# The first modulation weights between the halves of x, and a first projection in passes by operand

## The edit

The load of the first modulation weights is issued between the two halves of x. TensorE turns the tokens of the first batch entry, then computes the modulation, then turns those of the second. The first projection runs all its products with the high part of the weights before those with the low part, and waits for the low part only ahead of the latter. ScalarE casts the high part of the first q and k weights after it has written its half of h, where it did so ahead of the modulation. VectorE's program is unchanged: it takes the statistics of both halves before it normalises the first.

```diff
-            for t in range(2):
-                rows = slice(t * QT, (t + 1) * QT)
-                sp.dma_start(x_sb[:, rows, :], x_tok[:, rows, :]).then_inc(x_loaded[t], 16)
+            sp.dma_start(x_sb[:, 0:QT, :], x_tok[:, 0:QT, :]).then_inc(x_loaded[0], 16)
             sp.dma_start(w_first[:], mod_first).then_inc(mod_first_loaded, 16)
+            sp.dma_start(x_sb[:, QT:2 * QT, :], x_tok[:, QT:2 * QT, :]).then_inc(x_loaded[1], 16)
...
-            def turn_tokens():
+            def turn_tokens(b):
                 pe.wait_ge(ident_ready, 1)
-                for t in range(NB * QT):
+                for t in range(b * QT, (b + 1) * QT):
                     pe.wait_ge(xn_ready, t + 1)
...
-                pe.wait_ge(w_lo_ready, AT["qk", 0] + 1)
-                for k in (1, 0):
-                    pe.wait_ge(h_hi_ready[k], 1)
-                    for b in range(NB):
-                        for t in range(2):
-                            for part in (qk_hi, qk_lo):
+                pe.wait_ge(w_hi_ready, AT["qk", 0] + 1)
+                for part in (qk_hi, qk_lo):
+                    if part is qk_lo:
+                        pe.wait_ge(w_lo_ready, AT["qk", 0] + 1)
+                    for k in (1, 0):
+                        if part is qk_hi:
+                            pe.wait_ge(h_hi_ready[k], 1)
+                        for b in range(NB):
+                            for t in range(2):
                                 nc.tensor.matmul(pair_bank(0, b)[:, t], part[:, 0, w[t * KT + k]], h_hi[:, k, b * S:(b + 1) * S],
...
             warm_up(16)
-            turn_tokens()
+            turn_tokens(0)
             pe.wait_ge(silu_ready_c, 1)
             pe.wait_ge(mod_first_loaded, 16)
             modulation(0, w_first, range(2 * KT))
+            turn_tokens(1)
             warm_up(5)
             project_first()
...
             nc.scalar.activation(silu_c[:], c_chan_sb[:], ACT.Silu).then_inc(silu_ready_c, 1)
-            split_hi(("qk", 0))
             act.wait_ge(mod_ready, 1)
...
             modulate(0, h_hi_by_k, h_hi_ready)
+            split_hi(("qk", 0))
             act.wait_ge(h_hi_ready[1], 1)
             modulate(1, xnT, h32_ready)
```

## The program it belongs to

```python
mod = (_silu(c) @ wmod).reshape(16, 6, 1, 256)
sa, ca, ga, sb, cb, gb = (mod[:, n] for n in range(6))   # shift, scale, gate, twice
...
h = _layernorm(x) * (1 + ca) + sa            # x is [16, 256, 256] float32
qkv = einsum('bsh,hf->bsf', h, w_qkv)        # 16 heads of 128
scores = q @ k.T / sqrt(128); probs = softmax(scores)
values = einsum('bhqk,bhkd->bhkd', probs, v) # v weighted by the column sums of probs
x = x + ga * (values @ w_o)
h = _layernorm(x) * (1 + cb) + sb
x = x + gb * ffn(h)                          # mixture of 8 low-rank experts, top 2
```

## Baseline

| | |
|---|---|
| time, median of 3 runs | 257.44 us (257.19 to 258.11) |
| profiled execution, time | 257.98 us |
| span of its slowest core (core 6) | 256.2 us |
| spans of the eight cores | 252.4 to 256.2 us |
| granted TensorE clock, mean by core | 0.985 to 0.999 |
| PE busy in the span | 245.2 us (96%) |
| VectorE, ScalarE, GpSimd busy | 67%, 58%, 55% |
| DMA in slices 1 to 4 of 40 (6.4 us each) | 149, 306, 292, 313 GB/s |
| PEclk in slices 1 to 4 | 0.9, 0.9, 0.7, 0.9 |

### Its profile

How to read it: one execution, slowest core, us unless ns; L and a number is a source line. 1 busy time by engine, 2 the same in 40 slices (tenths; PEclk the granted TensorE clock), 3 DMA queues, 4 the chain that set the end, 5 groups by cost and what they waited for, 6 DMA issues and landing times. The chain is left out here.

```text
span 256.2 us, 5358 instructions; the slowest of 8 cores (252.4 to 256.2 us)
## 1 busy us (share of the span) xinstructions
PE 245.2 (96%) x1942; PEld 238.7 (93%) x1942; DVE 172.8 (67%) x391; ACT 148.7 (58%) x395; POOL 140.7 (55%) x152
## 2 busy tenths in 40 slices
PE   7899999999999999999999998969999999999994
PEld 7799999999999999999999998969999899999993
DVE  3355788878877678879977876496746684333364
ACT  2258788888888667767485682923455233222231
POOL 3225598888884625525344439868647834333320
PEclk9979999999999999999999999997999999999999
DMA  6998224365470000220200002041200001000001
GB/s 149 306 292 313 90 91 156 90 160 168 118 205 10 0 1 3 82 84 1 84 0 0 4 0 74 12 130 43 75 3 0 0 3 41 4 0 4 1 0 41
DMA packets 5786, 18.17 MB, mean 71 GB/s; under 512 B 896, under 2 KB 1408, under 8 KB 5632
## 3 DMA queue, kind: packets, MB, share of 16 engines
q1 hardware_dynamic: 5616, 17.84, 22.9%
q10 hardware_dynamic: 144, 0.00, 0.0%
HBM read 17.31 MB, written 0.52 MB: 70 GB/s over the span
## 5 line engine op out<-in xcount | busy, mean ns | idle before, releaser
L1392 POOL TENSOR_TENSOR wsum_lo<-wsum,wsum_hi 128x256 fp32r<-128x256 f32 (+1 forms) x24 | 22.2, 927 | 38.2 <-ACT wsum_hi L860 38.2
L1072 DVE TENSOR_REDUCE negmax<-ps_s 128x2 f32<-128x512 f32 x32 | 21.9, 688 | 15.5 <-PE ps_s L137 15.4
L1383 POOL TENSOR_TENSOR qk_lo<-raw_chunk,qk_hi 128x512 fp32r<-128x512 f32 x16 | 20.7, 1294 | 11.9 <-ACT qk_hi L820 11.9
L1415 POOL TENSOR_TENSOR first_weighted<-glu,weightT 128x256 f32<-128x256 f32 x14 | 11.3, 809 | 28.8 <-DVE glu L1199 28.8
L860 ACT CAST wsum_hi<-wsum 128x256 fp32r<-128x256 f32 (+1 forms) x24 | 11.5, 478 | 23.2 <-DVE wsum L1087 23.2
L843 ACT ACTIVATE probs<-ps_s,negmax 128x256 f32<-128x256 f32 x48 | 22.5, 473 | 3.4 <-DVE negmax L1072 3.4
L1383 POOL TENSOR_TENSOR vo_lo<-raw_chunk,vo_hi 128x512 fp32r<-128x512 f32 x16 | 20.7, 1296 | 5.8 <-ACT vo_hi L820 5.8
L1383 POOL TENSOR_TENSOR late_lo<-raw_chunk,late_hi 128x512 fp32r<-128x512 f32 x16 | 21.9, 1389 | 0.0
L904 ACT CAST v_hi<-second_weighted 128x256 fp32r<-128x256 f32 x14 | 5.7, 406 | 24.9 <-POOL second_weighted L1415 23.6
L1204 DVE TENSOR_TENSOR v_lo<-second_weighted,v_hi 128x256 fp32r<-128x256 f32 x14 | 9.4, 671 | 15.8 <-ACT v_hi L904 15.8
L135 PE MATMUL ps_o<-values_hi,vo_hi 128*128 128x256 f32 x64 | 18.4, 287 | 0.3 <-POOL values_lo L1396 0.3
(11 more groups left out here) (290 smaller groups left out, 1025.9 us busy)
## 6 DMA issues: line engine op xcount, KB each, us to landing
raw_chunk<-heads SPq DMA_DIRECT2D x15, 512.0 KB, 5.5
raw_chunk<-ffn SPq DMA_DIRECT2D x12, 512.0 KB, 4.2
mod_rest_sb<-mod_rest SPq DMA_DIRECT2D x1, 1024.0 KB, 11.8
x_sb<-x_tok SPq DMA_DIRECT2D x2, 256.0 KB, 3.3
mod_first_sb<-mod_first SPq DMA_DIRECT2D x1, 512.0 KB, 8.0
raw_chunk<-heads SPq DMA_DIRECT2D x2, 256.0 KB, 8.3
x2T<-x_chan SPq DMA_DIRECT2D x1, 512.0 KB, 13.2
yT<-y_out SPq DMA_DIRECT2D x4, 128.0 KB, 1.8
```

The source lines that it names most:

```text
L1072: nc.vector.tensor_reduce(negmax[:, j * QT:(j + 1) * QT], ps_s[j][:].rearrange("p (q s) -> p q s", q=QT), AX.X, ALU.max, negate=True).then ...
L1383: nc.gpsimd.tensor_tensor(lo, source, hi.bitcast(F32), ALU.subtract).then_inc(w_lo_ready, 1)
L1392: nc.gpsimd.tensor_tensor(wsum_lo[:, columns(i)], flat[:, columns(i)], wsum_hi[:, columns(i)].bitcast(F32), ALU.subtract).then_inc(wsum_lo ...
L1415: nc.gpsimd.tensor_tensor(target[:], glu[k][:], weightT[b][:, k, :], ALU.mult).then_inc(weighted[k], 1)
```

## Expected

The prediction took the start of the first projection, behind the loads, to set the end: 257.44 + 2.6 (late h) + 0.5 (cast) - 0.5 (clock and earlier landing) = 260.0 us, range 257.3 to 262.0 us.

## On the chip

New time over old: 1.017, so slower.

The changed kernel took 262.67 us (median of 4 runs, 262.13 to 263.5) where the kernel before took 257.77 us beside it: a ratio of 1.017, with a 95% interval of 1.0134 to 1.0207. By the medians it is slower by 4.9 us, by the ratio by 4.4 us: clearly more than the forecast 260.0 us, and outside its range of 257.3 to 262.0 us.

What follows compares the result with a forecast made beforehand.

Steps and rivals of the forecast that it cites:

- The start of the first projection sets the end: TensorE is busy nearly without a break from the first projection, so moving its start, 13.10 us, moves the end about equally.
- The second half of x lands near 9.6 us, where the weights landed: Loads: with 512 KB put ahead of it, that half lands near 9.6 us; its statistics started at 4.96 us before.
- The opposite case: Loads: second half of x lands by about 6.5 us, modulation done in time, clock drop disappears: about 255.8 us; chance of faster 0.13.
- The first half waits too, and h is written 2.6 us later: VectorE takes the second half's statistics before normalising the first, delaying TensorE's modulation: h near 14.6 us, 2.6 us later.
- The clock can go either way; 0.5 us were taken off for it and for an earlier landing: TensorE's clock: up to some 1.5 us comes back if the drop moves elsewhere, or more is lost; counted as -0.5 us.
- the case in which the modulation falls into the low clock: TensorE's modulation also runs at the low clock after longer idling: more time is lost, with no size given.
- The cast behind h costs 0.5 us: ScalarE's 0.62 us cast of the first weights now stands between its half of h and the first product: about 0.5 us more.
- The passes by operand repay nothing: First projection: the low part is hidden behind the first eight products, gaining nothing, since it was there in time before.

## Review

### Why the prediction was right in direction and wrong in size

The main cause of the 4.9 us is the place of the second half of x behind 512 KB of modulation weights, together with VectorE's program, which takes that half's statistics before it normalises the first half. On the slowest core the late half costs about 1.9 us by the wait itself and 1.8 to 1.9 us net by the low clock at which TensorE ran after idling for it; 0.5 us more stand between h and the first product. With the load order alone put back the changed kernel took 258.53 us (ratio to the kernel before 0.9995, 0.9964 to 1.0027); with the load order alone changed, the kernel before took 264.41 us (1.0212); and with the late load kept but the first half normalised ahead of it, 258.88 us (1.0019, 0.9994 to 1.0044).

Point by point, on the slowest core of each trace:

- *The start of the first projection sets the end.* Right. The first product of the values came 4.33 us later (17.53 to 21.86 us), the span 4.3 us. The projection itself started 4.88 us later (13.10 to 17.98 us) and gave 0.55 us back by being shorter.
- *The second half of x lands near 9.6 us, where the weights landed.* Right on the slowest core: its statistics started at 9.31 us, those before at 4.96 us. The opposite case, a landing by about 6.5 us, came on no core: on the other seven these statistics started at 7.65 to 8.60 us. The Trainium skill, page "DMA: Bandwidth & Descriptors", section "Queues, rings and completion order", says that each DMA engine consumes the descriptors of a ring in their order; the trace agrees, as the statistics of the half that was moved behind the weights started 4.35 us later.
- *The first half waits too, and h is written 2.6 us later.* The mechanism was right, the size was not. The steps that the forecast lists from the landing on add up to 14.3 us (9.6 + 1.1 + 0.7 + 0.5 + 1.92 + 0.5) and not to the 14.6 us that it used. h was written 4.35 us later (11.96 to 16.31 us; that this equals the delay of the statistics is chance). From the first turning to h the kernel needed 5.36 us; kept at full clock by 38 warm-up products in place of 16 it needed 2.90 us (13.01 to 15.91 us). So 4.35 - 2.46 = 1.89 us come from the late landing and 2.46 us from the clock.
- *The clock can go either way; 0.5 us were taken off for it and for an earlier landing.* This is the step that failed. The forecast named the case in which the modulation falls into the low clock, and left it out of the sum. TensorE idled from 7.8 to 10.95 us, and the granted clock had fallen to 0.50 before its next product: the modulation took 3.41 us instead of 1.92. The 2.46 us are partly repaid: the first projection took 3.88 us up to the values instead of 4.43, and the low clock ended in its middle (what its new order adds to this no run shows apart). Instead of -0.5 us the term measured about +1.9 us (2.46 - 0.55). The cores at full clock give nearly the same. From h to the values the kernel before took 4.31 to 4.33 us on four such cores and 5.57 us on its slowest, 1.26 us more. From the first turning to the values the changed kernel took 7.87 to 7.88 us on three such cores and 10.91 us on its slowest, 3.03 us more. The difference is about 1.8 us.
- *The cast behind h costs 0.5 us.* The size was right, and the reason wrong on the slowest core. The gap from h to the first product grew by 0.53 us there (1.14 to 1.67), but with the cast put back ahead of the modulation the time was 262.93 us and the gap 1.69 us on ScalarE's rows: the 5 warm-up products, 2.34 us at the low clock, fill it. At the full clock the reason holds: on cores 1, 4 and 6 of the changed kernel the gap is 1.56 to 1.57 us, and TensorE waits 0.56 to 0.57 us of it for the cast.
- *The passes by operand repay nothing.* Right as far as the time can tell: with the old load order and all the rest of the change the ratio was 0.9995. But the low part was not there in time on those three cores: GpSimd makes it from the high part, which is now cast late, and TensorE idles 0.16 to 0.17 us for it.

The sum by measured terms is 1.89 + 2.46 + 0.53 - 0.55 = 4.33 us; with -0.5 in place of the clock's +1.9 it would be 1.9 us, for about 259.4 us, near the forecast. The clock's 2.46 us rest on rows of two traces at the two levels. As a share of the whole time they are not as firm: with TensorE kept busy to 13.0 us the kernel took 261.46 us, a ratio of 1.011 (1.0079 to 1.0142) against 1.017 (1.0134 to 1.0207).

The Trainium skill, page "TensorE: Matmul & The Clock Gate", section "What's actually happening", puts it so: "the default state is throttled, and activity releases the throttle." The traces here agree: 0.50 behind the 3.1 us of idling, 1.00 through the same work when warm-up products had filled the wait.

### What to carry to other kernels

When a load is moved back in a queue, follow the program of every engine that waits for it: here VectorE's wait for the second half of x stood ahead of the normalising of the first, whose data had long landed, and putting that work first was worth nearly all of the 4.9 us. Price a wait of TensorE at the start twice, by its length and by the work behind it at the low clock, and write the second price into the sum if the chain of small products stands right behind the wait. The time of eight cores is that of the slowest, so the case in which the clock falls on the chain is the one to forecast, even where most cores escape it.

### What was not expected of the hardware

The same program met the clock differently on each core of one execution. In the profiled execution of the changed kernel the modulation took 1.84 to 1.85 us on four cores, and 2.08, 2.67, 3.41 and 3.41 us on the others. Those four have the shortest spans, 255.3 to 256.2 us; the others 257.1 to 260.5 us. The length of the idling ahead does not tell them apart: one core idled 1.28 us and took 2.67 us for the modulation, another idled 2.39 us and took 1.85 us.

An idling of 2.1 to 2.4 us, with 23 warm-up products, did not spare the modulation: the clock was still 1.00 when TensorE resumed, and fell while the 16 two-column products ran, which then took 2.77 to 3.29 us on three cores.

The granted clock read 1.00 from the first instruction on, but the warm-up products did not run so. With 38 of them, 10 to 14 records fell into each stretch of 2.0 to 2.3 us up to 8 us, and 20 to 21 into each 2 us from there to 12 us. At the start of a kernel the durations of the products tell more than the clock row.
